# Transposing all tiles of xn by the DMA crossbar, with paced loads of x and a last tile in three pieces

### Which function is being tuned?

```python
xn = layernorm(x)                        # per row of 1024
# attention-like layer on xn
logp = log_softmax(xn);  p = exp(logp)
cross = einsum('bid,bjd->bij', p, logp)
kl = sum(p * logp)[:, :, None] - cross
attn = softmax(-kl)                      # over j
a = einsum('bij,bjd->bid', attn, xn)
# feed-forward layer on xn, int weights scaled by 1/127
h = silu(xn @ wg.T) * (xn @ wu.T)        # 3072 wide
out = x + a + h @ wd.T
```

### Which lines change?

All 16 tiles of xn go through the DMA crossbar, right after GpSimd has written them; TensorE's transposes of xn, their PSUM banks and ScalarE's copies are gone. Score products of a tile of xn enter the list one step later (`k - 2` for `k - 1`). TensorE still transposes p of tiles 0 to 7. The loads of x are spread through SyncE's list and each waits until the load two before it has landed. The last down tile is computed, accumulated and stored in three pieces of 512, 256 and 256 columns, the last of them in another PSUM bank.

```diff
+LAST = [(0, 512, 6), (512, 256, 7), (768, 256, 0)]
...
-            for j in range(max(k - 1, 0) if k <= NT else NT):
+            for j in range(max(k - 2, 0) if k <= NT else NT):
...
-            for t in range(1, NT):
+            def load_x(t):
+
+                if t == 2:
+                    sy.wait_ge(s_x0[1], 16)
+                elif t > 2:
+                    sy.wait_ge(s_x[t - 2], 16)
                 sy.dma_start(out=xs(t), in_=x_r[:, t, :]).then_inc(s_x[t], 16)
-            for k in range(EARLY, NT + 1):
+
+            for t in range(1, 4):
+                load_x(t)
+            for k in range(NT + 1):
                 if k > EARLY:
                     sy.wait_ge(s_pc, k)
...
                         out=dc_view(xnT[:, :], k), in_=xtok_sl(k, 0, D),
                         transpose=True).then_inc(s_xnTd[k], 16)
-            for tt in range(NT):
+                if k + 4 < NT:
+                    load_x(k + 4)
+            for tt in range(NT - 1):
                 sy.wait_ge(s_acc, (NBLK - 1) * NT + tt + 1)
                 sy.dma_start(out=o_r[:, tt, :], in_=xs(tt)).then_inc(s_out, 16)
-            sy.wait_ge(s_out, NT * 16)
+            for i, (c0, n, _bk) in enumerate(LAST):
+                sy.wait_ge(s_acc, NBLK * NT + i)
+                sy.dma_start(out=o_r[:, NT - 1, c0:c0 + n],
+                             in_=xs(NT - 1)[:, c0:c0 + n]).then_inc(s_out, 16)
+            sy.wait_ge(s_out, (NT - 1 + len(LAST)) * 16)
...
-            def transp_xn(t):
-                te.wait_ge(s_xnc, t + 1)
-                if t >= 2:
-                    te.wait_ge(s_xnTe, t - 1)
-                for dc in range(NDC):
-                    o = tr_xn_bank(t) + dc * 128
-                    ins = te.transpose(ps_bf[:, o:o + 128],
-                                       xtok_sl(t, dc * 128, 128), sb_id[:, :])
-                ins.then_inc(s_xnTr, 1)
-
             def score(n):
                 j, t0, nt = UNITS[n]
-                if j < EARLY:
-                    te.wait_ge(s_xnTe, j + 1)
-                else:
-                    te.wait_ge(s_xnTd[j], 16)
+                te.wait_ge(s_xnTd[j], 16)
...
+                if (b, tt) == (NBLK - 1, NT - 1):
+
+                    for i, (c0, n, bk) in enumerate(LAST):
+                        if i == 2:
+                            te.wait_ge(s_acc, b * NT + tt - 2)
+                        for hcb in range(HBLK):
+                            ins = te.matmul(bank(bk, n),
+                                            hact_sl(hcb, tt * 128, 128),
+                                            wd_sl(b, hcb, c0, n),
+                                            start=(hcb == 0),
+                                            stop=(hcb == HBLK - 1))
+                        ins.then_inc(s_m5, 1)
+                    return
...
-            def evac_xnT(t):
-                a.wait_ge(s_xnTr, t + 1)
-                a.activation(dc_view(xnT[:, :], t), tr_view(tr_xn_bank(t)),
-                             AF.Copy).then_inc(s_xnTe, 1)
-
...
-                if 1 <= k <= EARLY:
-                    evac_xnT(k - 1)
...
-                for tt in range(NT):
+                for tt in range(NT - 1 if b == NBLK - 1 else NT):
...
+            for i, (c0, n, bk) in enumerate(LAST):
+                v.wait_ge(s_m5, NBLK * NT + i)
+                v.scalar_tensor_tensor(
+                    out=xs(NT - 1)[:, c0:c0 + n], in0=bank(bk, n),
+                    scalar=S127SQ, in1=xs(NT - 1)[:, c0:c0 + n],
+                    op0=ALU.mult, op1=ALU.add).then_inc(s_acc, 1)
```

More of the change, by code:

```diff
@@ L159, in build_nc @@
         s_nls = sem("neg_lse")
-        s_xnTe = sem("xnT_ev")
         s_m1e = sem("score_ev")
@@ L164, in build_nc @@
         s_pTr = sem("p_tr")
-        s_xnTr = sem("xn_tr")
         s_m1 = sem("score")
@@ L223, in tr_p_bank @@
             return (4 + t % 2) * 1024
-        def tr_xn_bank(t):
-            return (2 + t % 2) * 1024
         def dc_view(ap, t):
@@ L343, in attend @@
                     te.wait_ge(s_pTe, EARLY)
-                    te.wait_ge(s_xnTe, EARLY)
                 if ii == 1:
@@ L426, in _ @@
                 before = units // 2
-                between = (units - before) // 2
                 for _u in range(before):
@@ L432, in _ @@
                     transp_p(k - 1)
[L433 to L438, removed]
+                for _u in range(units - before):
                     score(n)
```

### What did one profiled run look like?

One profiled execution on the slowest core, in us unless ns is written; L12 is line 12 of the kernel. 1 busy time (PEld: TensorE's weight loads), 2 busy tenths in 40 slices (PEclk: granted clock), 3 DMA queues, 4 the chain that ended last, 5 costly groups with the idle time before them and its releaser, 6 DMA issues.

```text
span 751.7 us, 9374 instructions; the slowest of 8 cores (750.0 to 751.7 us)
## 1 busy us (share of the span) xinstructions
PE 732.3 (97%) x3784; PEld 366.8 (49%) x3784; DVE 244.7 (33%) x298; ACT 131.2 (17%) x212; POOL 29.6 (4%) x39
## 2 busy tenths in 40 slices
PE   3999999999999999999999999999999999999997
PEld 2664564664666544444444444444444444444443
DVE  5763020020022111551137211641147112731155
ACT  5886104103100111001110111001110111001100
POOL 2331000000000100000000000000000000000000
PEclk9999999999999999999999999999999999999999
DMA  8586000000510580631025300730043300000046
GB/s 252 198 107 119 2 1 0 1 1 1 85 28 1 86 139 0 99 41 30 1 35 78 56 1 1 112 51 7 1 65 47 57 0 1 0 2 0 1 167 280
DMA packets 24314, 40.48 MB, mean 54 GB/s; under 512 B 17728, under 2 KB 17728, under 8 KB 21968
## 3 DMA queue, kind: packets, MB, share of 16 engines
q0 software_dynamic: 2624, 18.91, 16.7%
q1 hardware_dynamic: 21648, 20.98, 10.0%
HBM read 46.17 MB, written 8.39 MB: 73 GB/s over the span
## 4 chain that ended last, share of the span: by engine, by line
PE 97%; DMA 1%; DVE 1%; issue 0%; POOL 0%; SPq 0%; DVEq 0%; POOLq 0%
PE ps L415 22%; PE ps L378 22%; PE ps L392 22%; PE ps L327 15%; PE ps L355 5%; PE ps L353 5%; PE ps L351 5%; DMA x_sb<-x 1%; PE ps L309 0%; PE ps L299 0%; POOL xntok L266 0%; DVE st_bn L534 0%; DVE x_sb L622 0%; DVE st_bn L538 0%; SPq L240 0%
## 5 line engine op out<-in xcount | busy, mean ns | idle before, releaser
L378 PE MATMUL ps<-xnT,pT_gu 128*128 128x512 bf16 x768 | 173.6, 379 | 0.0
L392 PE MATMUL ps<-xnT,pT_gu 128*128 128x512 bf16 x768 | 173.6, 379 | 0.0
L415 PE MATMUL ps<-ex_hd 128*128 128x512 bf16 x768 | 166.7, 379 | 0.0
L616 DVE TENSOR_TENSOR ex_hd<-scr,ps 128x1024 bf16<-128x1024 f32 x48 | 58.6, 1221 | 279.9 <-ACT scr L524 279.9
L622 DVE SCALAR_TENSOR_TENSOR x_sb<-ps,x_sb 128x1024 f32<-128x1024 f32 x96 | 117.0, 1224 | 41.8 <-PE ps L415 41.8
L524 ACT ACTIVATE scr<-ps 128x1024 f32<-128x1024 f32 x48 | 49.2, 1024 | 413.4 <-PE ps L392 413.4
L415 PEld LDWEIGHTS ps<-ex_hd 128*128 128x128 bf16 x768 | 75.1, 98 | 90.6
L392 PEld LDWEIGHTS ps<-xnT,pT_gu 128*128 128x128 bf16 x768 | 75.1, 98 | 90.6
L378 PEld LDWEIGHTS ps<-xnT,pT_gu 128*128 128x128 bf16 x768 | 75.2, 98 | 90.5
L327 PE MATMUL ps<-pT_gu,xnT 128*128 128x512 bf16 (+1 forms) x584 | 113.4, 355 | 0.0
L327 PEld LDWEIGHTS ps<-pT_gu,xnT 128*128 128x128 bf16 x584 | 57.1, 98 | 53.0
(11 more groups left out here) (30 smaller groups left out, 126.1 us busy)
## 6 DMA issues: line engine op xcount, KB each, us to landing
o<-x_sb SPq DMA_DIRECT2D x16, 512.0 KB, 2.9
x_sb<-x SPq DMA_DIRECT2D x15, 512.0 KB, 14.0
pT_gu<-wg POOLq DMA_DIRECT2D x6, 1024.0 KB, 10.6
pT_gu<-wu POOLq DMA_DIRECT2D x6, 1024.0 KB, 16.5
ex_hd<-wd POOLq DMA_DIRECT2D x6, 1024.0 KB, 10.6
x_sb<-x SPq DMA_DIRECT2D x2, 256.0 KB, 2.9
xnT<-xntok SPq DMA_TRANSPOSE x8, 3.3
pT_gu<-ptile SPq DMA_TRANSPOSE x8, 3.3
```

The lines of the kernel that those rows point to most:

```text
L378: te.matmul(gate[:, q * 512:(q + 1) * 512], wg_sl(b, dc, hcb), xnT_sl(dc, th * 1024 + q * 512, 512), start=(dc == 0), stop=(dc == NDC - 1))
L392: ins = te.matmul(up[:, q * 512:(q + 1) * 512], wu_sl(b, dc, hcb), xnT_sl(dc, th * 1024 + q * 512, 512), start=(dc == 0), stop=(dc == NDC ...
L415: ins = te.matmul(out[:, q * 512:(q + 1) * 512], hact_sl(hcb, tt * 128, 128), wd_sl(b, hcb, q * 512, 512), start=(hcb == 0), stop=(hcb == ...
L616: v.tensor_tensor(out=hact_sl(hcb, th * 1024, 1024), in0=e32_sl(idx), in1=unit2((2 * idx + 1) % 4), op=ALU.mult).then_inc(s_hact, 1)
```

### How long did it take before?

| | before |
|---|---|
| time, median of 3 runs | 752.77 us (752.42 to 752.78) |
| the profiled execution's own time | 753.25 us |
| its span on the slowest core | 751.7 us |
| TensorE busy | 732.3 us, 97% of the span |
| VectorE, ScalarE, GpSimd busy | 244.7, 131.2, 29.6 us |
| granted TensorE clock, mean of each core | 0.999 to 1.000 |
| loads of a tile of x, issue to landing, median of 15 | 14.0 us |
| stores of a tile, issue to landing, median of 16 | 2.9 us |

### What happened to the run time?

The edit hardly moved the run time (-0.17%).

| | before | after |
|---|---|---|
| median | 752.77 us | 751.53 us |
| ratio | | 0.9983 (95% interval 0.9976 to 0.9989) |
| span of the profiled execution, slowest core | 751.7 us | 750.3 us |
| start of tile 1's statistics, mean of 8 cores | 8.96 us | 8.58 us |
| start of attention, mean of 8 cores | 80.67 us | 79.04 us |

The kernel is faster by 1.24 us, 0.17%, where 4.8 us were forecast. The last row has few samples: it scatters between 4.2 and 5.1 us from core to core in the kernel after.

The account below looks back on a forecast made before the run. The prediction took TensorE's gapless stretch, its start, work and what follows, to bound the kernel: 2.7 - 0.5 + 1.5 + 1.1 = 4.8 us, from 752.8 to 748.0 us, range 744.8 to 751.8 us.

Parts of the forecast that it names:

- TensorE bound: Whole kernel: TensorE, busy in 97% of the span, runs without a gap from 24.2 us to the last down product.
- The transpositions of xn that leave TensorE, 1.5 us: In TensorE's gapless stretch: three transposes of xn, costing 0.45, 0.60 and 0.45 us, go away, saving 1.5 us.
- The earlier transpositions, worth nothing by themselves: On TensorE before 24 us: the xn transposes there stood between waits, so removing them gains nothing by itself.
- The front 2.7 us earlier, less 0.5 us of gap: At the start: paced loads land tile 1 beside tile 0, VectorE's tiles start 2.7 us earlier, less a 0.5 us gap.
- Using xnT a step later takes little, a gap of 0.5 us: Before TensorE's gapless stretch: later use of xnT costs little, as score products start at 17.6 us; 0.5 us allowed near step 6.
- The crossbar costs nothing: DMA, per step: transposition about 2 us plus x 1.5 us, slightly over the front's pace; x asked four tiles ahead; no cost.
- The worry of the prediction: SyncE's queue, steps 8 to 11: loads and transpositions block each other, TensorE loses 8 us, ending at 756 us; slower: 0.10.
- The end, 1.1 us: After TensorE stops: last accumulate about 0.4 us instead of 1.22 us, its store a quarter as large; together 1.1 us saved.

### Why was the prediction wrong?

Forecast were 4.8 us, measured 1.24 us (752.77 to 751.53 us). The main cause is the forecast's largest term, a front 2.7 us ahead: tile 1 of x still landed late, and its statistics started only 0.4 us earlier. The second is the end, forecast at 1.1 us and worth nothing.

**TensorE bound: right.** Everything but the first 25 and the last 5 us is without gaps in both kernels, to within 0.25 us on the slowest core.

**The transpositions of xn that leave TensorE, 1.5 us: right for the three it counted.** The three within the gapless stretch cost 0.45, 0.60 and 0.45 us before. This is what the change really gains: on the slowest core attention began 1.50 us earlier, the span is 1.4 us and the median 1.24 us shorter (752.77 to 751.53 us).

**The earlier transpositions, worth nothing by themselves: not quite.** Without them TensorE was busy for 3.9 us instead of 7.2 us between 8 and 20 us, and its clock rose from 1.2 to 2.4 GHz at 24.08 us instead of 19.93 us on the slowest core (means 23.0 and 19.8 us). In two kernels that kept them, with the pacing or the split tail added, it rose at 18.9 and 19.9 us on average, so the late rise goes with the missing work. Until then eight products of 256 columns took 1.9 us instead of 1.0 us. The cost is some 0.4 us on the slowest core and 1.1 us on another, an estimate from when p was ready there. The prediction had no term for it.

**The front 2.7 us earlier, less 0.5 us of gap: this is the step that failed.** It read VectorE's wait of 2.71 us for tile 1 as the price of fourteen later loads on the same engines. It isn't. Tile 1's statistics started at 8.96 us before and 8.58 us after (means). With only the pacing of the loads, two at a time, added to the kernel before they started at 8.48 us and the kernel took 752.55 us against 752.79 us, the same within its interval. Even with all later loads of x held until tile 1 had landed they started at 8.23 us, since the DMA engines moved only 115 to 199 GB/s between 4 and 7 us on the slowest core, and 132 to 233 GB/s over these 3 us on every core. The three times agree that the lead to be had from less sharing is 0.4 to 0.7 us. The wait was also read from one core: on four of the eight it was only 0.25 to 1.03 us before the change, as the second half of tile 0 was the late one there, so even tile 1 without any wait would have been worth some 2 us to the slowest core (an estimate from spans and waits).

It isn't tile 1 alone either: with tiles 1 to 3 computed from tile 0's data the kernel took 752.19 us; where that gave the front a lead, it then waited 0.5 to 2.6 us for tile 4, whose paced load landed 7.2 us after its issue on one core. On the slowest core the failed term brought 0.25 us of its 2.2 us (TensorE's gapless stretch at full rate began 1.23 us later, against 0.87 us for two quarters, units of score work of 128 columns, more done by then and 0.61 us for a fourth transposition gone). The end took 0.1 us more instead of 1.1 us less, and 0.25 us were lost within the stretch: 0.25 + 1.5 - 0.25 - 0.1 = 1.4 us, the difference of the spans.

**Using xnT a step later takes little, a gap of 0.5 us: the slowest core has no such gap, and what counts is another thing.** The later use does cost about 0.86 us of early work on the slowest core. With each tile's score products put back one step earlier in the list, the kernel took 753.72 us, 2.2 us more: TensorE then waited for xnT on every core, up to 1.36 us at a time. Of the 2.2 us, 1.4 us lie in the span of the slowest core; the rest lies outside the spans and isn't explained.

**The crossbar costs nothing: right only because of the later use and the spread loads.** In the kernel after 0.25 us are lost inside the stretch. The worry of the prediction, that loads and both transpositions block each other in SyncE's one queue, was real: an issue of a transposition took up to 4.02 us in the kernel after, and 4.09 us with the earlier use, where it takes 1.22 us on a free queue. With the loads issued all at once the kernel took 764.73 us: the first xnT landed at 32.5 us. So spreading and pacing the loads earns its place, by 13.2 us, for a purpose that the prediction didn't give it.

**The end, 1.1 us: failed.** The accumulate's part was right (1.31 us after TensorE before, 0.52 us after), but the stores took it back. The prediction took a store of a quarter of the size as cheaper; it landed in 3.5 us after the change, where the median of the whole ones is 2.9 us, and SyncE needs 1.72 us for its three issues. With only the split of the last tile added to the kernel before it took 752.79 us, exactly what that kernel took.

**Left open.** Why the DMA engines are slow from 4 to 7 us isn't shown; only that sharing with later loads of x is not the reason. GpSimd's load of the 32 KB identity matrix is in flight in the same stretch in every kernel (4.2 to 6.3 us to landing), and no run moved it. Tile 1's load was not started later or cut otherwise, so whether time or amount sets the dip wasn't tried. No run keeps TensorE busy before 20 us to bring the rise of its clock forward without another change, so what the rise costs is an estimate.

### What carries over to other kernels?

A wait for a load tells that it is late, not why: before an earlier landing goes into a sum, look at the GB/s of the stretch while few loads are in flight, and look at the same wait on all cores, since the slowest of them sets the time. Work taken from an engine's idle stretch is not always free to take: here TensorE's clock then rose 3.2 us later. If equal products differ in duration with no idle time between them, suspect the clock before a wait. A queue that carries both bulk loads and short transfers on which compute hangs needs the loads spread and paced, since a transposition behind fifteen loads landed 20.3 us after its issue and the median was 4.4 us with two at a time; and the consumer's list should ask for the result late enough to hide the longer landing. Splitting a last tile moves the last accumulate forward, but three stores in place of one pay nearly the full landing time each.

### What did the runs show of the hardware?

- From 4 to 7 us of the span the DMA engines show shares up to 1.35 but move 102 to 199 GB/s on the slowest cores of the kernels before and after and of the one with the later loads held, against 344 GB/s from 12 to 14 us and 339 GB/s from 24 to 28 us in the kernel before, at a share of 1.0.
- Over these 3 us every core moved 132 to 233 GB/s in those three kernels. Which load the dip delays differs by core: the second half of tile 0 on some, tile 1 on the others.
- Products of 256 columns started 213 ns apart until TensorE's clock rose and 109 ns apart afterwards (1.2 and 2.4 GHz). The rise came at 19.93 us on the slowest core of the kernel before, with TensorE busy for 7.2 of the 12 us from 8 to 20 us, and at 24.08 us after, with 3.9 us busy. The window rows print a granted clock of 1.00 even before the rise.
- The issue of a transposition by SyncE takes 1.22 us on a free queue and up to 4.09 us among loads and other transpositions, and holds back all that stands after it in SyncE's list.
- A store of 128 KB in rows of 1 KB lands in 2.8 us (split tail alone) and 3.5 us (kernel after), one of 512 KB in 2.9 us (medians, slowest core).
